# Key spreading on POOL, expert weights split in the second layer, and an output copy ahead of an exponential

### Which function is being tuned?

```python
x = x + L0_xattn(layernorm(x), ctx)   # 16 heads of 8 features, biases on q, k, v, o
x = x + L0_ffn(layernorm(x))          # int8-like rounding, scale from max|x| over all batches
x = x + L1_xattn(layernorm(x), ctx)   # masked, no bias on q and k
x = x + L1_ffn(layernorm(x))          # router top 4 of 16 experts + shared expert

scores = einsum('bhqd,bhkd->bhqk', qh, kh) / sqrt(8)
attn = softmax(scores); out = einsum('bhqk,bhkd->bhqd', attn, vh)

def _swiglu(x, wg, wd, wu):           # weights w1, w2, w3: (16, 128, 128); sw1, sw2, sw3 shared
    return silu(x @ wg.T) * (x @ wu.T) @ wd.T
```

### Which lines change?

The multiplications that spread the keys move from VectorE to POOL, but for the first chunk. The loads and splits of the experts' weights move from the first layer's steps to the second layer, with two raw buffers in place of one. In every step ScalarE copies the turned output (`keep_out_F`) ahead of the fourth exponential (`probs(t_, 3)`) instead of behind it. The first scores also wait for the low part of the first keys.

```diff
--- before.py
+++ after.py
@@ -241,12 +241,13 @@
                 if first:
                     CX = osb("CX", [P, 2, CT])
                     NWT = osb("NWT", [P, 2, 2, CB])
-                    w_raw = osb("w_raw", [P, n_w])
-                    w_in, w_split = sem("expert_weights_loaded"), sem("expert_weights_split")
                     cx_in = [sem(f"ctx_loaded{u}") for u in range(2)]
                     st0, agg0, xn1, pstep = sem("stats_in"), sem("moments_in"), sem("x_out_normed"), sem("norm_step")
                     spread, last_root = sem("k_spread"), sem("last_root")
                     stored_k = [sem(f"k_stored{u}") for u in range(2)]
+                else:
+                    w_raw = osb("w_raw", [P, 2, n_w])
+                    w_in, w_split = [sem(f"expert_weights_loaded{n}") for n in range(3)], sem("expert_weights_split")
                 st1, agg1 = sem(f"stats_out_{t}"), sem(f"moments_out_{t}")
                 xn0, biased = sem(f"x_normed_{t}"), sem(f"x_biased_{t}")
                 piece_mm, kept, low = (sem(f"{n}_{t}") for n in ("piece_mm", "piece_kept", "low_made"))
@@ -407,22 +408,34 @@
                             nc.gpsimd.tensor_tensor(xs, xs, BO[:, L, :].unsqueeze(1).to_broadcast([P, CB, D]),
                                                     ALU.add).then_inc(biased, 1)
 
+                        def spread_k(c):
+
+                            u = q_slot(c)
+                            pool.wait_ge(spread, c)
+                            pool.wait_ge(kept, order[c, K_PIECE] + 1)
+                            if c >= 2:
+                                pool.wait_ge(s_mm, 2 * (c - 1) * CB)
+                            for h in range(HG):
+                                ins = nc.gpsimd.tensor_scalar(KD[:, u, h, :], HL[:, u, k_hi, :], head_mask[:, h:h + 1],
+                                                              None, ALU.mult)
+                            ins.then_inc(spread, 1)
+
                         def split_weights(n):
 
                             a, b = (("w1", "sw1"), ("w3", "sw3"), ("w2", "sw2"))[n]
                             hi, lo = (part[:, n * n_w:(n + 1) * n_w] for part in (w_hi, w_lo))
-                            pool.wait_ge(w_in, 32 * (n + 1))
-                            nc.gpsimd.tensor_copy(hi, w_raw[:, :]).then_inc(w_split, 1)
+                            pool.wait_ge(w_in[n], 32)
+                            nc.gpsimd.tensor_copy(hi, w_raw[:, n % 2, :]).then_inc(w_split, 1)
                             pool.wait_ge(w_split, 2 * n + 1)
-                            nc.gpsimd.tensor_tensor(lo, w_raw[:, :], hi, ALU.subtract).then_inc(w_split, 1)
+                            nc.gpsimd.tensor_tensor(lo, w_raw[:, n % 2, :], hi, ALU.subtract).then_inc(w_split, 1)
 
                         def load_weights(n):
                             a, b = (("w1", "sw1"), ("w3", "sw3"), ("w2", "sw2"))[n]
-                            if n:
-                                pool.wait_ge(w_split, 2 * n)
-                            raw = w_raw[:, :].rearrange("p (e i) -> p e i", i=D)
-                            pool.dma_start(raw[:, 0:E, :], w[a]).then_inc(w_in, 16)
-                            pool.dma_start(raw[:, E, :], w[b]).then_inc(w_in, 16)
+                            if n >= 2:
+                                pool.wait_ge(w_split, 2 * (n - 1))
+                            raw = w_raw[:, n % 2, :].rearrange("p (e i) -> p e i", i=D)
+                            pool.dma_start(raw[:, 0:E, :], w[a]).then_inc(w_in[n], 16)
+                            pool.dma_start(raw[:, E, :], w[b]).then_inc(w_in[n], 16)
 
                         if first:
                             prepare_pool(pool, root)
@@ -436,15 +449,19 @@
                                         add_bias(c)
                                     if c < chunks - 1 and s == 4 * c + CB + TL + 3:
                                         normalise_out(c)
-                                for n in range(3):
-                                    if s == 4 + 8 * n:
-                                        load_weights(n)
-                                    if s == 7 + 8 * n:
-                                        split_weights(n)
+                                for c in range(1, chunks + 1):
+                                    if s == (4 * c - 4 if c > 1 else TL):
+                                        spread_k(c)
                             own_power(pool, last_root)
                         else:
+                            load_weights(0)
+                            load_weights(1)
                             own_power(pool, root)
                             add_bias(0)
+                            split_weights(0)
+                            load_weights(2)
+                            split_weights(1)
+                            split_weights(2)
 
                     @block.tensor
                     def _(pe):
@@ -492,6 +509,8 @@
                             for k in range(2):
                                 if not first:
                                     nc.tensor.matmul(bank[at + k], identb, maskS, start=True, stop=False)
+                            if first and b == 0 and half == 0:
+                                pe.wait_ge(low, low_order[0, K_PIECE] + 1)
                             if half == 0 and b % CB == 0:
                                 pe.wait_ge(kept, order[c, Q_PIECE] + 1)
                                 if first:
@@ -710,10 +729,10 @@
                                 nc.scalar.copy(BO[:, :, :], bank[7][:, 0:2 * D]).then_inc(biases_made, 1)
                                 act.wait_ge(clips_in, 16 * len(clip_loads))
                                 nc.scalar.activation(SIG[:, :], clips[:, :], ACT.Exp, scale=-1.0).then_inc(expd, 1)
+                            if alive(o - 1):
+                                keep_out_F(o - 1)
                             if alive(t_):
                                 probs(t_, 3)
-                            if alive(o - 1):
-                                keep_out_F(o - 1)
                         if first:
                             ffn_weights_act(act)
 
@@ -736,14 +755,11 @@
                             nc.vector.scalar_tensor_tensor(HL[:, u, part + 1, :], piece_bank(c, p), bqk[:, weights, bias:bias + 1],
                                                            HL[:, u, part, :], ALU.add, ALU.subtract).then_inc(low, 1)
 
-                        def spread_k(c):
-
-                            u = q_slot(c)
-                            dve.wait_ge(kept, order[c, K_PIECE] + 1)
-                            if c >= 2:
-                                dve.wait_ge(s_mm, 2 * (c - 1) * CB)
+                        def spread_first_k():
+
+                            dve.wait_ge(kept, order[0, K_PIECE] + 1)
                             for h in range(HG):
-                                ins = nc.vector.tensor_scalar(KD[:, u, h, :], HL[:, u, k_hi, :], head_mask[:, h:h + 1],
+                                ins = nc.vector.tensor_scalar(KD[:, 0, h, :], HL[:, 0, k_hi, :], head_mask[:, h:h + 1],
                                                               None, ALU.mult)
                             ins.then_inc(spread, 1)
 
@@ -830,9 +846,8 @@
                                     normalise_own()
                             if alive(o - 2):
                                 moments_out(o - 2)
-                            for c in range(chunks + 1 if first else 0):
-                                if s == (4 * c - 4 if c > 1 else (-8, TL)[c]):
-                                    spread_k(c)
+                            if first and s == -8:
+                                spread_first_k()
                             for c, p in at_step.get(s, []):
                                 if (c, p) in low_order:
                                     make_low(c, p)
```

### What does the profiler show before the change?

The page is one execution under the profiler, slowest core; times in us unless marked ns, Lnnn a source line. Parts: engine busy times, 40 slices in busy tenths (PEclk is TensorE's granted clock), DMA queues, the critical chain, the costliest instruction groups (busy, mean ns, idle before and its releaser), DMA issues. The chain is left out here.

```text
span 326.0 us, 6613 instructions; the slowest of 8 cores (323.2 to 326.0 us)
## 1 busy us (share of the span) xinstructions
PE 279.0 (86%) x2256; PEld 148.1 (45%) x2256; DVE 237.1 (73%) x571; ACT 192.8 (59%) x398; POOL 141.6 (43%) x190
## 2 busy tenths in 40 slices
PE   6799899999999999999888457765699985999995
PEld 5356354655455465555444343315422453543331
DVE  2868888989999898888978737997557134755454
ACT  1253677777767776776767249992012761754543
POOL 8363884862998369560415105451200001044542
PEclk9999799999999999999999959995955897699999
DMA  7945537534753437425001000000011000000000
GB/s 180 264 138 139 146 63 221 152 94 134 212 136 99 139 90 225 122 59 161 3 2 51 2 0 0 0 2 2 1 52 46 3 2 0 0 2 0 0 2 32
DMA packets 24419, 24.24 MB, mean 74 GB/s; under 512 B 3665, under 2 KB 22418, under 8 KB 24002
## 3 DMA queue, kind: packets, MB, share of 16 engines
q1 hardware_dynamic: 23280, 19.62, 22.2%
q0 software_dynamic: 528, 3.34, 3.2%
q10 hardware_dynamic: 578, 0.86, 0.9%
HBM read 16.33 MB, written 7.34 MB: 73 GB/s over the span
## 5 line engine op out<-in xcount | busy, mean ns | idle before, releaser
L664 ACT ACTIVATE PT<-PS 128x512 f32<-128x512 f32 x144 | 84.7, 599 | 19.0 <-PE PS L520 18.3
L767 DVE TENSOR_REDUCE M<-PS 128x8 f32<-128x1024 f32 x72 | 87.8, 1219 | 9.0 <-PE PS L501 7.3
L520 PE MATMUL PS<-QDW,KPB 97*128 97x512 f16 x144 | 55.9, 396 | 0.5
L544 PE MATMUL PS<-PT,VR 128*25 128x128 f32 x1152 | 38.7, 275 | 0.0
L501 PE MATMUL PS<-KD,HL 32*128 32x512 f16 x144 | 30.7, 419 | 2.5 <-DVE M L767 1.7
L544 PEld LDWEIGHTS PS<-PT,VR 128*25 128x25 f32 x1152 | 28.8, 103 | 7.7 <-issue 5.3
L1360 POOL TENSOR_TENSOR HLE<-HE,HH 128x512 f16<-128x512 f32 x15 | 17.3, 1156 | 29.7 <-ACT HH L1449 29.7
L149 POOL TENSOR_TENSOR RSTD<-VAR,CONST 128x4 f32<-128x4 f32 x4 | 4.1, 1022 | 55.9 <-DVE VAR L136 55.9
L917 PE MATMUL PS<-onesf 128*128 128x128 f32 x114 | 22.7, 367 | 4.1 <-PEq L1092 1.8
L675 ACT COPY OT<-PS 128x256 f32<-128x256 f32 x36 | 13.4, 372 | 20.1 <-PE PS L544 20.1
L379 POOL TENSOR_TENSOR NWT<-MV,CONST 128x4 f32<-128x4 f32 x14 | 2.8, 203 | 51.7 <-DVE MV L783 26.9
(11 more groups left out here) (209 smaller groups left out, 603.2 us busy)
## 6 DMA issues: line engine op xcount, KB each, us to landing
k_scratch<-HL SPq DMA_DIRECT2D x27, 128.0 KB, 2.7
KPB<-k_scratch SPq DMA_DIRECT2D x9, 384.0 KB
q_scratch<-HL SPq DMA_DIRECT2D x27, 128.0 KB, 2.8
QDW<-q_scratch SPq DMA_DIRECT2D x36, 96.0 KB
w_raw<-in_w POOLq DMA_DIRECT2D x3, 1024.0 KB, 5.7
CX<-in_ctxT SPq DMA_DIRECT2D x9, 256.0 KB, 4.4
X<-in_x SPq DMA_DIRECT2D x8, 256.0 KB, 6.8
packed<-in_packed ACTq DMA_DIRECT2D x1, 581.0 KB
```

The lines of the kernel that those rows point to most:

```text
L520: nc.tensor.matmul(bank[2 + g % 2], KP[u][0:MROW + 1, g, tok], QD[u][0:MROW + 1, g, :, tok], start=first, stop=True).then_inc(st_mm, 1)
L544: ins = nc.tensor.matmul(bank[4][32 * c:32 * c + VS, half * S:(half + 1) * S], values[:, start:start + VS], PT[:, b % 2, n // HG, n % HG * ...
L664: nc.scalar.activation(PT[:, b % 2, g, :], bank[2 + g % 2], ACT.Exp, scale=SCALE).then_inc(exped, 1)
L767: nc.vector.tensor_reduce(M[:, b % 2, 2 * HG * half:2 * HG * (half + 1)], PS[:, at:at + 1024].rearrange("p (h t) -> p h t", t=S), AX.X, AL ...
```

### What were the times without the change?

| What | Value |
| --- | --- |
| Median of 3 executions | 327.96 us |
| The profiled execution's own time | 327.79 us |
| Its span (slowest of 8 cores; 323.2 to 326.0 us) | 326.0 us |
| PE busy | 279.0 us (86%) |
| DVE busy | 237.1 us (73%) |
| ACT busy | 192.8 us (59%) |
| POOL busy | 141.6 us (43%) |
| Key spreading on DVE (L746), 36 operations | 10.0 us |
| Splitting the experts' weights on POOL (L415 and L417), 6 operations | 6.0 + 13.0 us |
| Granted TensorE clock, 90 to 150 us | 1.00 of full speed |

### What was expected?

The prediction took TensorE to set the pace in the first layer's steady stretch. It summed 328.0 - 4 (gains) + 5.5 (stall) + 2.2 (weight DMA issue) = 331.7, said 331 us with a little absorbed, range 325 to 335 us.

### What happened to the run time?

Change in run time: +3.6%.

The changed kernel took 342.37 us (median of 4 runs, 340.97 to 360.02), against 329.63 us for the kernel before over 4 runs (327.92 to 338.72). The ratio is 1.0355, with a 95% interval from 1.0292 to 1.0418: slower by 3.6%. Executions in which one die ran at a lower clock throughout are left out of the ratio. The profiled execution took 340.97 us.

What follows compares the result with a forecast made beforehand.

Steps and rivals of the forecast that it cites:

- the stall: First layer, second chunk's key spread on POOL, 40.2 to 42.7 us: TensorE stands still about 5.5 us before the scores.
- 4 us of gains: First layer: about 3 us from the copy's new place and 1 us from less VectorE work, together minus 4 us.
- 614 ns: Assumed time of each of the spread's four operations on POOL, from the nearest POOL tensor-scalar form.
- the old start of the scores: Scores needing the second chunk's spread ran at 37.12 us before; the spread was to end at 42.7 us.
- 3 us for the copy: Output copy ahead of the last exponential: 0.1 us for each of 33 steps, about 3 us gained.
- 1 us for VectorE's relief: Four spreading operations per chunk off VectorE mostly free idle time: 1 us gained over the seven steady chunks.
- The 16 us: Copy's place returns the whole weight-load wait, 0.48 us in each of 33 steps: about 320 us; faster by over 1%: 0.15.
- 2.2 us for four transfers: Second layer: POOL issues four weight DMAs, 2.4 us, ahead of the norm's power; everything waits: plus 2.2 us.
- nothing for transfers and splits: Second layer: three splits at 6.3 us each plus transfers end near 260 us, before POOL is needed at about 272: no cost.

### Why was the prediction wrong?

The direction was right and the size was not: about 3 us more were forecast (331 us from 328 us), and 12.7 us more were measured (329.63 to 342.37 us), above the stated range of 325 to 335 us. By stages of the median core, the stall and the steps right behind it cost 10.4 us where 5.5 us were forecast, the steady steps gained 2.6 us where 4 us of gains were forecast, the first network took 1.4 us more where nothing was forecast, and the second layer 2.4 us more where 2.2 us were.

**The main cause.** One POOL job, the head spreading of the second chunk's keys, came too late for TensorE. It stood behind a bias addition and took 6.20 us (39.49 to 45.7 us), and TensorE waited 10.77 us for it (5.4 to 10.8 us on the eight cores). With only this chunk's spread put back on VectorE the ratio to the kernel before fell from 1.0355 to 1.003 (0.9991 to 1.0068; 330.94 against 330.33 us). With it still on POOL, but ahead of the first bias addition, where POOL had been idle, it was 0.9947 (0.9914 to 0.998; 328.94 us). So it is this job's duration at this place: the other seven spreads on POOL cost nothing that the time shows.

**The stall was foreseen and mis-sized.** The forecast said that this spread would start at 40.2 us, take four times 614 ns and stop TensorE for about 5.5 us. The start was right (39.49 us). The term that failed is the duration: an operation took 1564 ns and four took 6.20 us instead of 2.5 us. The 614 ns came from another tensor-scalar operation on POOL, float32 with constants, while this one reads half precision and multiplies by a column in memory. Same name and size of tile, 2.5 times the time; which of the differences costs it wasn't tried. The Trainium skill, GPSIMD Engine Reference, section 4.1, calls one-input operations on POOL roughly line-rate. The trace doesn't agree for this form: 1.56 us on POOL against some 0.28 us an operation on VectorE.

**The stall was also counted from too late a moment.** The forecast subtracted the old start of the scores, 37.12 us, from the new end of the spread. But that start was not the earliest possible. On the core of that row (4) TensorE had been busy up to it, in part at the lower clock: two matmuls that make keys took 1.92 us there and 1.02 us on the changed kernel's core 5. On six of the eight cores it had waited 0.5 to 1.9 us for VectorE's spread. In the changed kernel TensorE had finished its last matmul before the wait at 35.1 us. By the forecast's own times the wait was to be 5.6 us (37.1 to 42.7 us). Of the 5.2 us more that it took, 3.1 us are the later end of the spread and 2.0 us the earlier arrival of TensorE. The 10.8 us of standing still cost 9.4 us from one step's maxima to the next (14.6 instead of 5.1 us). The steps behind it, first run at the lower clock after the stall (the product with the values took 1.92 us instead of 1.07 us), took 1.0 us more than before, and 1.7 us more than with this one spread back on VectorE.

**The gains were about right in size, but the changed kernel got less of them.** Forecast: 3 us for the copy, 1 us for VectorE's relief. With the copy alone the first layer's attention ran 2.4 us shorter; with the other parts added the steady steps took 1.6 us less again, and since moving the weights alone left them at 106.8 us, that is the spread's move. TensorE did set the pace there: 7.7 us less VectorE work brought only this. The changed kernel kept the 2.6 us of the steady steps, but its last steps took 21.6 us at the median as before, not 20.6 us. And the first network, which the forecast left alone, took 48.6 instead of 47.2 us in the changed kernel and with the copy alone; why isn't shown. The 16 us that the forecast named as the strongest way to be faster never came: the projection's wait for the copy vanished from the list of waits, but the copy's new place brought only 1.1 us in the steady steps: most of that wait had lain behind running matmuls.

**The second layer: the issue was priced, the traffic was not.** The forecast charged 2.2 us for four transfers issued ahead of the norm's power, and nothing for transfers and splits, which would be done before the experts. The power did start 2.6 us later against its variance (2.8 instead of 0.2 us behind it), and the splits were done in time (269.8 us, with POOL next needed at 286.28 us). The forecast's 2.2 us and the median's 2.4 us agree by luck, since the two kernels ran this stage at different clock levels, as told below. With the weights alone moved, three cores at the same lower level as before took 41.9 to 42.0 us against 40.0 us, so the issue was priced about right. What the forecast overlooked is that the attention's own small transfers share the DMA engines with 3.3 MB of weights. The rows of maxima, landing times in us, of the kernel before (core 4) and of the changed one (core 5), from 230 to 275 us:

```profile
DMA to landing us min/median/max: 1.7/1.7/2.5
```

```profile
DMA to landing us min/median/max: 1.6/4.4/7.8
```

TensorE waited for such a row in the changed kernel, by 1.9 to 4.1 us on seven of eight cores, and on none before. With the second chunk's spread early on POOL, the weights' bytes nearly gone and the issues kept, the landing was 1.7 us again and the attention fell from 42.4 to 38.2 us at the median. The bytes cost where the clock was up during the maxima (42.3 to 44.5 us with them, 37.9 to 38.3 us without) and hardly where it was down (41.4 to 41.7 and 41.2 to 41.3 us): there the maxima themselves last 12.4 us instead of 9.4 us, and the row lands in time. The Trainium skill, DMA: Bandwidth & Descriptors, section "Issuing engines are not separate DMA queues", says that transfers started by different engines run on the same 16 DMA engines and interleave. The landing times agree.

**What no step of the forecast held: the clock.** The second layer's attention took 40.0 us on the six cores of the kernel before that were granted 0.50 of TensorE's full clock during its maxima (1.2 GHz), and 34.9 and 35.9 us on the two that had 1.00 for most of it. With the copy alone all eight cores got the upper level and 34.2 to 35.2 us. The stretch of the eight maxima took 12.4 us at 0.50, with TensorE busy throughout, and 9.4 us at 1.00, with VectorE busy throughout. What decides the level isn't shown. Against the copy alone the changed kernel's 42.4 us are 8.2 us lost, not the 2.4 us that a comparison with the kernel before shows: seven of its eight cores had the upper level during the maxima, and that hid most of the price.

The traces split the 8.2 us. On core 2 of the changed kernel (42.4 us) the first maxima came 3.6 us later after the stage's start than on core 0 with the copy alone (10.6 instead of 7.0 us): 2.6 us of it is the power behind the issues, and about 1 us goes with a stretch at 0.50 before the maxima. The wait for the row of maxima (2.09 us) makes 2.2 us (10.5 instead of 8.3 us from the first maxima to the first transposed scores). The last 2.2 us (21.2 instead of 19.0 us from there to the end) go with the clock again: it fell to 0.50 at 262.7 us, during that wait, and came back at 269.6 us. Here are the 6 us behind the first transposed scores on this core, and on core 5 of the kernel without the bytes, where TensorE did not wait and the rest took 19.0 us; the clock is the third figure from the end:

```profile
263.40:269.40 6.00, 5.26 (x16) 1.29 (x20) 0.00 (x0) 4.52 (x8) 5.92 (x3) 0.50 0.01 1
```

```profile
248.60:254.60 6.00, 5.27 (x51) 2.19 (x49) 1.37 (x2) 5.10 (x11) 5.92 (x3) 1.00 0.02 4
```

The splits are not the cause: the changed kernel's one core that did not wait for the row took 19.2 us from there to the end, with the same splits. Putting the power ahead of the transfers brought 4.1 us at the median, from 42.4 to 38.3 us; 2.0 to 2.3 us of that show on cores at the lower level (39.4 against 41.4 to 41.7 us), and the rest goes with the upper level at the layer's start on the other six and with a wait for the row of only 0.7 us on four of them.

### What carries over to other kernels?

When work moves to another engine, price it by an operation of the same types and kind of operand, and ask for every instance of it when the first consumer needs it and what stands ahead of it in the new queue: seven spreads of 6.2 us were free here, and the eighth cost 10.4 us. A wait in the pipeline's first steps deserves its own look, since the steady stretch says nothing of it. Loads moved out of a busy stage meet the small transfers of the next one, and their bytes count there as well as their issue. Compare such a stage core by core at equal granted clock: its median moved by 2.4 us here while the price was 8.2 us.

### What did the runs show of the hardware that was unexpected?

- A multiplication of 128x512 half-precision values by a column took 1564 ns on POOL on average (1556 to 1579 ns over all eight cores), 2.5 times the 612 ns of a float32 one with two constants.
- A POOL memset of 3.73 us stretched a VectorE tensor-scalar operation from 1.30 to 4.96 us. POOL's spreads did nothing of the kind to the maxima: those took 1219 ns on average before and after. The Trainium skill, GPSIMD Engine Reference, section 8, says that POOL shares its SBUF interfaces with VectorE, with contention for VectorE instructions in a 2-port mode or with two SBUF inputs; the stretched operation agrees with a shared port, and its mode no run here shows.
- VectorE's spread of one chunk, 1.1 us when undisturbed, took 3.3 to 3.75 us where three POOL tensor-tensor operations over 128x512 float32 ran through it (two cores with the second chunk's spread back on VectorE, two with the copy alone), and TensorE waited 2.1 to 3.7 us for it.
- The same stage at the same work took 40.0 or 34.9 us on different cores of one execution, along with the granted clock (0.50 or 1.00).
